# Ten activation quantisers of a fused block: one step dropped on VectorE, one small product moved to GpSimd

### Which function is being tuned?

```python
def _quantize_elem(x, ebits, mfrac, max_norm):
    ax = jnp.abs(x)
    priv = jnp.floor(jnp.log2(jnp.where(ax == 0, 1.0, ax)))
    priv = jnp.maximum(priv, float(-2 ** (ebits - 1) + 2))
    scale = jnp.exp2(priv - mfrac)
    return jnp.clip(jnp.round(x / scale) * scale, -max_norm, max_norm)

def _quantize_mx(x, ebits, mfrac, emax_elem, max_norm):   # blocks of 32 along the last axis
    amax = jnp.max(jnp.abs(xb), axis=-1, keepdims=True)
    sexp = jnp.floor(jnp.log2(jnp.where(amax == 0, 1.0, amax))) - emax_elem
    scale = jnp.exp2(jnp.clip(sexp, -127.0, 127.0))
    return _quantize_elem(xb / scale, ebits, mfrac, max_norm) * scale

gate = _mx_linear(x, w_gate); up = _mx_linear(x, w_up)    # activations: 2, 3, 2, 7.5
return _mx_linear(jax.nn.silu(gate) * up, w_down)
```

### Which lines change?

The diff is complete. In the new kernel `block_top` is split: `block_peak` is its reduction alone, and the weights' quantisers still call the whole. The quantiser of the activations calls `block_peak`, writes the exponent bits with a signal on the new semaphore q_powers, and waits for that signal in place of its own counter. The lower bound is left out, so that the inverse and the factor are made from the power itself. VectorE makes the factor only in quantiser 9. In the others GpSimd waits for q_powers and makes it with a tensor_scalar (128x32 float32, twice a multiplication, by 16 and by 1), then waits as before for q_rounded and, from the third on, for q_turned, then for its own factor, and multiplies.

```diff
--- before.py
+++ after.py
@@ -427,7 +427,7 @@
             gates_done gate_z gate_abs em_in em_out ge_turned ge_copied mb_ready
             decay_in decay_out decay_spread qstate_ready keys_ready state_done state_ready
             e_done d_done qk_done c_done pvc_done pvc_copied t3_done h_read h_squared h_summed means_made
-            mx_scaled q_rounded q_ready last_q_ready q_turned xqt_copied gu_done sil_done inter_ready it_copied dn_done x_final out_stored
+            mx_scaled q_powers q_rounded q_ready last_q_ready q_turned xqt_copied gu_done sil_done inter_ready it_copied dn_done x_final out_stored
             v_seq a_seq g_seq""".split()
         names += [f"w_loaded{i}" for i in range(4)] + [f"mx_loaded{i}" for i in range(2)]
         names += [f"{n}_loaded{i}" for n in ("wg", "w2") for i in range(WR)]
@@ -609,9 +609,12 @@
 
                 if k == NQ - 1:
                     return
+                gp.wait_ge(s["q_powers"], k + 1)
+                seq.add(gp.tensor_scalar(bl[:, k % 2, 3, :], bl[:, k % 2, 0, :], 16.0, 1.0, ALU.mult, ALU.mult))
                 gp.wait_ge(s["q_rounded"], k + 1)
                 if k >= 2:
                     gp.wait_ge(s["q_turned"], k - 1)
+                seq.wait()
                 gp.tensor_tensor(b3(q_out[:, k % 2, :]), b3(q8[:, k % 2, :]), blocks(bl[:, k % 2, 3, :]),
                                  ALU.mult).then_inc(s["q_ready"], 1)
 
@@ -1550,10 +1553,13 @@
             b3 = lambda ap: ap.rearrange("p (b e) -> p b e", e=32)
             blocks = lambda ap: ap.unsqueeze(2).broadcast_to([P, ap.shape[1], 32])
 
+            def block_peak(src, top):
+
+                seq.add(v.tensor_reduce(top, src.rearrange("p (b e) -> p b e", e=32), AX.X, ALU.max, apply_absolute_value=True))
+                seq.wait()
+
             def block_top(src, top, power):
-
-                seq.add(v.tensor_reduce(top, src.rearrange("p (b e) -> p b e", e=32), AX.X, ALU.max, apply_absolute_value=True))
-                seq.wait()
+                block_peak(src, top)
                 seq.add(v.tensor_scalar(power.bitcast(U32), top.bitcast(U32), EXP_BITS, None, ALU.bitwise_and))
                 seq.wait()
 
@@ -1732,13 +1738,13 @@
                     v.wait_ge(s["mx_quant"], NMX)
                 if k >= 2:
                     v.wait_ge(s["q_ready"], k - 1)
-                block_top(src, mam[:, :], bl[:, b, 0, :])
-
-                seq.add(v.tensor_scalar(bl[:, b, 1, :], bl[:, b, 0, :], 2.0 ** -120, None, ALU.max))
-                seq.wait()
-                seq.add(v.tensor_scalar(bl[:, b, 2, :].bitcast(I32), bl[:, b, 1, :].bitcast(I32), -1.0, float(0x7F000000 - (4 << 23)),
+                block_peak(src, mam[:, :])
+                v.tensor_scalar(bl[:, b, 0, :].bitcast(U32), mam[:, :].bitcast(U32), EXP_BITS, None, ALU.bitwise_and).then_inc(s["q_powers"], 1)
+                v.wait_ge(s["q_powers"], k + 1)
+                seq.add(v.tensor_scalar(bl[:, b, 2, :].bitcast(I32), bl[:, b, 0, :].bitcast(I32), -1.0, float(0x7F000000 - (4 << 23)),
                                         ALU.mult, ALU.add))
-                seq.add(v.tensor_scalar(bl[:, b, 3, :], bl[:, b, 1, :], 16.0, None, ALU.mult))
+                if k == NQ - 1:
+                    seq.add(v.tensor_scalar(bl[:, b, 3, :], bl[:, b, 0, :], 16.0, None, ALU.mult))
                 seq.wait()
                 seq.add(v.tensor_tensor(b3(q_tmp), b3(src), blocks(bl[:, b, 2, :]), ALU.mult))
                 seq.wait()
```

More of the change, by code:

```diff
@@ L1551, in _, with block_top @@
             blocks = lambda ap: ap.unsqueeze(2).broadcast_to([P, ap.shape[1], 32])
-            def block_top(src, top, power):
+            def block_peak(src, top):
                 seq.add(v.tensor_reduce(top, src.rearrange("p (b e) -> p b e", e=32), AX.X, ALU.max, apply_absolute_value=True))
                 seq.wait()
+            def block_top(src, top, power):
+                block_peak(src, top)
                 seq.add(v.tensor_scalar(power.bitcast(U32), top.bitcast(U32), EXP_BITS, None, ALU.bitwise_and))
```

### Where does the old version spend its time?

One profiled execution on the slowest core, in us unless ns is written; L12 is line 12 of the kernel. 1 busy time (PEld: TensorE's weight loads), 2 busy tenths in 40 slices (PEclk: granted clock), 3 DMA queues, 4 the chain that ended last, 5 costly groups with the idle time before them and its releaser, 6 DMA issues. The chain is left out here.

```text
span 442.2 us, 6976 instructions
## 1 busy us (share of the span) xinstructions
PE 395.6 (89%) x2452; PEld 242.5 (55%) x2452; DVE 339.3 (77%) x852; ACT 156.4 (35%) x235; POOL 138.6 (31%) x160
## 2 busy tenths in 40 slices
PE   6899989999999989999967999999878789877784
PEld 3466565545556545655645777765544356543343
DVE  4488469695637999598898868689795975699896
ACT  3456426524312112512263334331116364340331
POOL 4008910078203333535422635033112140011230
PEclk9999999999999999999979999999899989989899
DMA  8920000022302332414989920990000860000001
GB/s 276 249 85 1 4 7 3 1 83 73 108 0 71 84 83 69 142 33 141 178 189 136 162 96 1 149 162 1 0 1 16 150 98 1 2 1 12 13 14 59
DMA packets 33715, 32.69 MB, mean 74 GB/s; under 512 B 3877, under 2 KB 32785, under 8 KB 33681
## 3 DMA queue, kind: packets, MB, share of 16 engines
q1 hardware_dynamic: 31088, 28.99, 29.6%
q0 software_dynamic: 992, 1.68, 1.2%
q10 hardware_dynamic: 1600, 1.57, 1.1%
HBM read 28.04 MB, written 4.19 MB: 73 GB/s over the span
## 5 line engine op out<-in xcount | busy, mean ns | idle before, releaser
L927 PE MATMUL bank<-xnT,wexp 128*128 128x512 f32 x192 | 89.4, 603 | 1.6 <-DVE wT L1536 1.6
L927 PEld LDWEIGHTS bank<-xnT,wexp 128*128 128x128 f32 x192 | 35.7, 193 | 38.2 <-issue 32.1
L953 PE MATMUL bank<-wexp,wT 128*128 128x256 f32 x192 | 50.8, 389 | 2.2 <-DVE x L1547 2.1
L1216 ACT ACTIVATE silu_sb<-bank 128x512 f32<-128x512 f32 x32 | 19.1, 598 | 87.7 <-PE bank L927 87.6
L1411 DVE TENSOR_SCALAR probs<-probs,hi 128x512 f32<-128x512 f32 x64 | 34.1, 587 | 15.2 <-ACT probs L1166 15.1
L615 POOL TENSOR_TENSOR mx_grid<-parts,bl 128x1024 bf16<-128x1024 fp8e4 x9 | 17.2, 1908 | 87.8 <-DVE parts L1746 87.8
L953 PEld LDWEIGHTS bank<-wexp,wT 128*128 128x128 f32 x192 | 35.2, 192 | 12.1 <-issue 8.2
L1166 ACT ACTIVATE probs<-bank 128x1024 f32<-128x1024 f32 x32 | 32.1, 1026 | 26.9 <-PE bank L839 26.9
L600 POOL TENSOR_TENSOR mxraw<-mxraw,mx_grid 128x512 f32<-128x512 f32 x12 | 15.3, 1273 | 77.7 <-DVE mx_grid L1581 77.7
L770 PE MATMUL bank<-identb 128*128 128x512 bf16 x164 | 37.4, 379 | 1.2 <-ACT wT L1281 1.2
L839 PE MATMUL bank<-qrep,krep 32*128 32x256 f32 x256 | 27.2, 399 | 1.3 <-issue 1.0
(11 more groups left out here) (276 smaller groups left out, 791.7 us busy)
## 6 DMA issues: line engine op xcount, KB each, us to landing
wexp<-in_L_ffn_W SPq DMA_DIRECT2D x28, 256.0 KB, 4.5
krep<-part_dram SPq DMA_DIRECT2D x32, 128.0 KB, 6.0
qrep<-part_dram SPq DMA_DIRECT2D x32, 128.0 KB, 4.8
wexp<-in_L_ffn_Wg SPq DMA_DIRECT2D x14, 256.0 KB, 4.4
part_dram<-parts POOLq DMA_DIRECT2D x4, 384.0 KB, 3.0
part_dram<-parts SPq DMA_DIRECT2D x4, 384.0 KB, 5.8
x<-in_x ACTq DMA_DIRECT2D x2, 512.0 KB, 7.4
ctx<-in_ctx SPq DMA_DIRECT2D x2, 512.0 KB, 7.2
```

The lines of the kernel that those rows point to most:

```text
L927: mm = pe.matmul(bank[:, bk, :], lhs, rhs, start=(kk == 0 and q == 0), stop=(kk == KC - 1 and q == len(terms) - 1))
L953: mm = pe.matmul(bank[:, 2 + pair, D * t:D * t + D], hid[k % 2][m][:, col:col + P], wexp[:, k % WR, 2, m, :], start=(m == 0), stop=(m == 1))
L1216: act.activation(silu_sb[:, w % 2, :], bank[:, 0, :], ACT.Silu if direct else ACT.Tanh, scale=1.0 if direct else 0.5).then_inc(s["sigmoid_ ...
```

### How long did it take before?

| | |
|---|---|
| median of 3 runs | 444.19 us (443.68 to 444.24) |
| the profiled execution | 443.92 us |
| its span, first to last instruction | 442.2 us |
| TensorE busy | 395.6 us, 89% |
| VectorE busy | 339.3 us, 77%, 852 instructions |
| ScalarE busy | 156.4 us, 35% |
| GpSimd busy | 138.6 us, 31% |
| mean granted TensorE clock | 0.976 |

### What did the forecast say?

VectorE's quantisers were taken to bound the path, with TensorE bounding the cell stage; 8 x 0.31 plus 0.22 made 2.70 us, less 0.2 for port and wait, 2.5: from 444.19 to 441.7 us, range 440.8 to 443.6.

### Faster or slower?

The edit saved 0.59% of the run time.

The changed kernel's executions took 439.16 to 445.51 us, median 441.51 (22 of them), beside a median of 443.94 (442.79 to 445.96) for the kernel before. The ratio is 0.9941, 95% interval 0.9924 to 0.9958: 2.6 us faster, between 1.9 and 3.4. Predicted were 441.7 us and a range of 440.8 to 443.6. In a later comparison on another chip (eight executions, median 440.87 us beside 444.60) the same kernel had the ratio 0.9902, interval 0.9864 to 0.9940, which is 2.7 to 6.0 us.

The account below looks back on a forecast made before the run.

Parts of the forecast that it names:

- Bound 0.22 us: Lower-bound step on VectorE in all ten quantisers: leaving it out saves 0.22 us each time.
- factor 0.09 us: Factor step on VectorE in quantisers 0 to 8: moving it to GpSimd saves 0.09 us each.
- Quantisers 0 to 2: Quantisers before the cell stage: claimed on the path, 0.31 us each; the rival that only the tail counts had 0.12.
- Quantiser 5: Tail quantiser, claimed alone off the path: its 0.31 us saving falls into VectorE's idle time.
- the 1.01 us of idle time: VectorE's wait behind quantiser 5, before 414.43 us, claimed to absorb that quantiser's 0.31 us.
- GpSimd's product: New 128x32 factor product on GpSimd in nine quantisers: taken as 250 ns, hidden in GpSimd's idle time.
- its large product: GpSimd's multiplication after the clip: claimed on the path once, in quantiser 4, the added wait costing 0 to 0.08 us.
- The port: SBUF contention of GpSimd's new product with VectorE's big product: 0.02 us on each of eight quantisers.
- the rival by the whole record: GpSimd's product holds VectorE's big product for a whole 250 ns: net gain 0.9 us, 443.3 us; chance 0.14.
- the 0.2 us taken off for port and wait: Deduction from the 2.70 us of steps for port contention and GpSimd's added wait, leaving 2.5 us.
- The clock: TensorE's 1.2 GHz fall near 411 us may shift: up to 1.3 us more gain (chance 0.08) or 0.4 less.

Follow-up runs that it names:

- e6: The changed kernel with quantisers 0, 1 and 2 as before (bound kept, factor on VectorE); ratio 0.9945 to the kernel before.
- e1: The kernel before with only the lower bound left out, VectorE still making the factor; ratio 0.9940.
- e9: The changed kernel with both the one-step inverse of e7 and the filler matmuls of e8; median 440.68 us, ratio 0.9886 to the kernel before.
- e10: e9 with 9 more filler matmuls ahead of quantiser 1's turn and 5 ahead of quantiser 2's; median 437.11 us, ratio 0.9814 to the kernel before.
- the changed kernel again: The changed kernel, unaltered, run again beside e7, e8 and e9 on the same chip; it left a profile at 444.59 us.
- e7: The changed kernel with the inverse made from the maxima in one step, the mask for the factor following; ratio 0.9898 to the kernel before.
- e8: The changed kernel with more filler matmuls around quantiser 4's turn (50 for 42 ahead, 5 after); ratio 0.9889 to the kernel before.
- e4: The changed kernel with an extra, unused GpSimd product in front of the factor; ratio 0.9865 with 128x256, 1.0010 with 128x512.
- e3: The changed kernel with GpSimd making its factor only after the clip; its large product starts 0.45 us after the clip in place of 0.09.

### Why was the prediction right?

- **The steps.** Bound 0.22 us, factor 0.09 us, together 0.31: measured 0.22, 0.09 and 0.29 to 0.31 in each quantiser, each half alone as well. Right.
- **Who is on the path.** Quantisers 0 to 2 were put there against a chain view that stopped. e6 gave 0.29 and 0.31 us back for 0 and 1; quantiser 2's share is hidden in that run by the clock and stands in the table. Quantiser 5 was called off the path, and it is, in every profile. The reason given, the 1.01 us of idle time, was in good part the clock's; where the clock stays up the margin is as little as 0.1 us, and up to 0.12 us of quantiser 5's step might count.
- **GpSimd's product.** 250 ns taken, 217 measured. Hidden, as said. I had put its large product on the path once; it is there twice (quantiser 3 by the port), which costs nothing here because the added wait moved nothing.
- **The port.** 0.02 us taken per quantiser, nothing measured. The hold that was read from one place in the trace held at two further sizes within 0.02 us; the rival by the whole record fell.
- **The total.** 2.5 us predicted, 2.6 measured, 1.9 to 3.4. By the steps 8 x 0.31 + 0.22 = 2.7; the 0.2 us taken off for port and wait were not there. That the total came out within 0.1 us is in part luck: the later comparison had 0.9902, which would be 4.4 us and below the stated range, and e1, with about three quarters of the change by the steps, had the same ratio as the whole of it. The rows of the table carry the account, not the total.
- **The clock.** Named as a rival near 411 us and given 0.4 us of loss or 1.3 us of gain. In the first profile it gave 0.4 us of gain there, which no step of the change made. The place was not the only one, and the size was too small. The larger lottery is at 354 to 368 us, worth 4 us and more, and the changed kernel's executions scatter over 6.4 us, more than twice the gain; in its profile at 444.59 us that place accounts for 4.2 (36.24 against 32.00). No profile of one execution could show it: the one of before happened to be of the short kind. Whether the change itself alters the odds stays open: a mean clock of 0.980 or more stands in 6 of the changed kernel's 30 executions, and in 3 of the 66 of the kernel before that ran beside the experiments.

### What carries over to other kernels?

Where an engine is a chain of small dependent steps, price a step by start-to-start distance: a dependent one is worth its whole distance (0.22 us), one beside another only what it delays the wait (0.09 us). In these traces work moved to GpSimd was free while its record ended no later than 0.14 us after VectorE next wanted two SBUF inputs, so keep such an instruction small (128x32 cost nothing here, 128x512 all of the gain). And before fine-tuning below one per cent, look where TensorE waits and the clock falls: holding it up there took the ratio from 0.9886 (e9) to 0.9814 (e10), more than the whole change. Filler must end before the work that it waits beside is due: 0.2 us of that gain went where it didn't.

### What did the runs show of the hardware?

- In five profiled executions (e6, the changed kernel again, e7, e8, e9) TensorE was busy for 10 of 10 us between 358 and 368, and yet its mean clock there was 0.51 to 0.68: it was at the 1.2 GHz level for 6 to 10 of them, and for 9 to 10 us of the cell stage, which begins earlier. In four of the five it had been down since the wait before; in e6 it had come up and fallen again. In the changed kernel's first profile it was 1.00 there.
- A GpSimd instruction that VectorE's two-input product keeps out is recorded with its whole waiting time (1.07 and 1.16 us in place of 0.22), and ends 0.07 to 0.09 us after that product; the clip that follows is not lengthened (0.69 us).
- A VectorE instruction that GpSimd keeps out begins 0.13 to 0.16 us before GpSimd's record ends, for records of 0.40, 0.62 and 1.91 us (e4, e3, the changed kernel).
- Filler matmuls in TensorE's waits delay what follows only where they run over: 13 more in e8 cost nothing in the chain, and of the 27 more in e10 the group ahead of quantiser 4's turn cost 0.2 us.
